# Output projection in pairs of 64-row matmuls with a bank each, the two banks added by VectorE

## The chip, the cores and the metric

The kernel runs on all 8 cores of one Trainium2 chip. The metric is the device time in microseconds of the slowest core; lower is better. Each core computes a quarter of one of the two sequences, 2048 rows, and no core waits for another.

## The reference

One layer of attention and a feed-forward part that both read the same normalised rows:

```python
xn = _layernorm(x)                                  # x: 2 x 8192 x 1024, float32
q = xn @ q_w.T + q_b
xd = conv(xn, conv_w, stride 2, kernel 3, per channel) + conv_b
k, v = xd @ k_w.T + k_b, xd @ v_w.T + v_b           # 4096 rows each
att = softmax(q k^T / sqrt(64))                     # 16 heads
attn = (att v) @ out_w.T + out_b
h = gelu(rms_norm(xn) @ ternary(w_up).T)            # 4096 wide
ffn = rms_norm(h) @ ternary(w_down).T
y = x + attn + ffn
```

The part that is changed is `(att v) @ out_w.T`, and the addition that makes y.

## The kernel before

The program of each engine is written out by hand, with semaphores between the engines. It has three stages.

In the first, up to about 414 us, the rows are normalised, transposed, convolved and multiplied by the weights of q, k and v; q, k and v go to DRAM.

In the second, up to about 1800 us, TensorE goes through 32 blocks (8 groups of two heads by 4 tiles of 512 query rows). A cycle of the loop at lines 1261 to 1280 takes two chunks of 128 keys: `scores` (L1137, L1139), `values` (L1158) and the sums of the denominators (L1167). `scores` is a pair of matmuls of 64 contracted rows each, one for each head, which read partitions 0 to 63 and 64 to 127 and write two banks. Between them stand the matmuls of the feed-forward part, `up` (L1219) and `down` (L1235). ScalarE does the exponentials (L682). VectorE copies the sums of a block out of PSUM (L924, L928), takes the reciprocal (L936), multiplies (L939) and writes the block into attnT with the bias of v (L941). The feed-forward part plus x and out_b goes to y_sc in DRAM, a tile of 128 rows at a time (the store is L514).

The third stage is the one that is changed. attnT holds att v transposed: 8 groups of 128 features in the partitions, 2048 rows in the free dimension. owT holds the transposed weights of the output projection in the same 8 groups. A call `out_rows(i)` makes half a tile, here called a row i: tile tt = i // 2 of 128 output rows, and 512 of its 1024 columns. It is 8 matmuls (L1254), one for each group, of 128 contracted rows and 512 columns, which accumulate in one of four PSUM banks, ps[i % 4]. ps[0] to ps[3] are free from the last exponential on. Row i from 4 on waits for v_out of row i - 4.

VectorE adds the bank to the same half of a buffer yt (L1025). There are four such buffers of 128 x 1024 float32, yt[t % 4] for tile t. SP loads them from y_sc (L369), the first four at once when the last store to y_sc has landed, each later one when the store of the tile that had the buffer has landed (semaphores d_y). When both halves of a tile are added, POOL issues its store to y (L549). So a buffer goes round: load, two adds, store, next load.

The banks ps[4] and ps[5] are pNum and pDen, the accumulators of a block; VectorE's copies L924 and L928 of the last block are the last that read them, and v_raw and v_den count these. ps[6] and ps[7] serve the feed-forward part and `spread` (L1184).

Of the kernel before, what the change touches and what calls it, by code (L numbers as in the profile page):

```python
# [15 lines left out]
S, NQ, D, H, F = 8192, 2048, 1024, 16, 4096  # L16
CKV, QTS = 512, 512
G = D // 128
# [19 lines left out]
NBLK = G * NQT  # L38
# [78 lines left out]
def build_nc():  # L117
# [25 lines left out]
    def sb(name, shape, dt, scope=es):  # L143
        return scope.enter_context(nc.sbuf_tensor(name, shape, dt))

    def sem(name):
        return es.enter_context(nc.semaphore(name))

    def sems(name, n):
        return [sem(f"{name}{i}") for i in range(n)]  # L150
# [43 lines left out]
    attnT = sb("attnT", [128, G * NQ], BF16)  # L194
# [10 lines left out]
    owT = sb("owT_sb", [128, G * D], BF16)  # L205
    yt = [sb(f"yt{i}", [128, D], F32) for i in range(4)]
# [15 lines left out]
    ps = [pW[i // 2][:, (i % 2) * 512:(i % 2) * 512 + 512] for i in range(8)]  # L222
# [25 lines left out]
    v_raw, v_den, v_rcp, v_num, v_att = (sem(n) for n in ("v_raw", "v_den", "v_rcp", "v_num", "v_att"))  # L248
# [4 lines left out]
    d_ob, d_ow, d_xo2, d_yp = sem("d_ob"), sem("d_ow"), sems("d_xo2", 2), sems("d_yp", 2)  # L253
    p_up, a_g, a_sq, v_acc, p_ss, a_l2, a_e2, v_rms, v_r2 = (
        sem(n) for n in ("p_up", "a_g", "a_sq", "v_acc", "p_ss", "a_l2", "a_e2", "v_rms", "v_r2"))
    g_xo, p_dn, v_y, p_out, v_out = (sem(n) for n in ("g_xo", "p_dn", "v_y", "p_out", "v_out"))
    d_yt, d_y = sems("d_yt", 4), sems("d_y", 4)

    SMALL = 7 * 16
# [457 lines left out]
    def dve_program(v):  # L717
# [303 lines left out]
        for i in range(2 * NOWN * QSUB):  # L1021
            t, half = divmod(i, 2)
            v.wait_ge(p_out, i + 1)
            v.wait_ge(d_yt[t % 4], 16 * (t // 4 + 1))
            v.tensor_add(yt[t % 4][:, half * 512:half * 512 + 512], ps[i % 4][:, 0:512],  # L1025
                         yt[t % 4][:, half * 512:half * 512 + 512]).then_inc(v_out, 1)

    def pe_program(t):
        t.wait_ge(d_small, SMALL)
# [2 lines left out]
        for g in range(G):  # L1032
            ins = t.transpose(pT[0][:, g * NOWN:(g + 1) * NOWN], nbuf[1][0:NOWN, g * 128:(g + 1) * 128],
                              ident_sb[0:NOWN, 0:NOWN])
# [205 lines left out]

        def out_rows(i):
            tt, half = divmod(i, 2)
            if i < 4:
                t.wait_ge(a_e, NBLK * KVG)
            else:
                t.wait_ge(v_out, i - 3)
            if i == 0:
                t.wait_ge(d_ow, 16)
                t.wait_ge(v_att, (G - 1) * NQT + 3)
            if i == 24:  # L1250
                t.wait_ge(v_att, NBLK)
            for dc in range(G):
                c = dc * NQ + tt * 128
                ins = t.matmul(ps[i % 4][:, 0:512], attnT[:, c:c + 128],  # L1254
                               owT[:, dc * D + half * 512:dc * D + half * 512 + 512],
                               start=(dc == 0), stop=(dc == G - 1))
            ins.then_inc(p_out, 1)

        scores(0)
# [22 lines left out]
        for i in range(2 * NOWN * QSUB):  # L1282
            out_rows(i)

    with nc.Block() as blk:
        blk.sync(sp_program)
        blk.gpsimd(pool_program)
        blk.vector(dve_program)
        blk.scalar(act_program)
        blk.tensor(pe_program)  # L1290
# [45 lines left out]
```

## Time and profile before

| what | us |
|---|---|
| median of 3 runs | 1870.56 |
| lowest, highest | 1866.38, 2010.73 |
| the profiled execution | 1868.04 |
| its span on the slowest core (core 0) | 1865.9 |
| spans of the 8 cores | 1845.1 to 1865.9 |
| PE busy (share of the span) | 1663.7 (89%) |
| ACT busy | 1391.8 (75%) |
| DVE busy | 756.8 (41%) |
| POOL busy | 165.2 (9%) |

PE is TensorE's matmuls, PEld its weight loads, DVE is VectorE, ACT is ScalarE, POOL is GpSimd and SP is SyncE. The span is the time from the first to the last instruction of one core; the device time of the execution lies a little over it. A busy share is a mean over stages that have different limits. A matmul's record is longer than the time it keeps the engine from the next one, since matmuls overlap in the pipeline: what counts is the time from start to start. A few records of matmuls can be missing.

### The profile page before, as it was taken

Reading aid. Unit: us, or ns where it says so; the run is one execution under the profiler, and the core shown is the slowest. Engines: PE = TensorE matmul, PEld = TensorE weight load, DVE = VectorE, ACT = ScalarE, POOL = GpSimd, SP = SyncE. Lnnn points to the kernel's source line nnn. Section 1 sums busy time; section 2 is a strip of 40 time slices with the busy share of each in tenths; the row PEclk is TensorE's granted clock in tenths of the full one; section 3 lists DMA queues with packets and bytes.
Section 4 is the critical chain, followed back from the end, with each engine's and each line's share of the span. In section 5 each row is a group of like instructions: output and inputs, shape, how many; then the busy total and the mean of one; then the engine's idle time right before and its main releaser. Section 6 shows DMA issues by size and latency. Waiting matters only on the chain.

```text
span 1865.9 us, 34668 instructions; the slowest of 8 cores (1845.1 to 1865.9 us)
## 1 busy us (share of the span) xinstructions
PE 1663.7 (89%) x12444; PEld 605.4 (32%) x12444; DVE 756.8 (41%) x972; ACT 1391.8 (75%) x1568; POOL 165.2 (9%) x207
## 2 busy tenths in 40 slices
PE   3777699993877988799999999999999999899998
PEld 2333345441222422222223422224322234222233
DVE  3427688744784758822112231122231123211223
ACT  2445487744886699998997699996799886799940
POOL 1111111120000000100100010010001100010001
PEclk9888899997999999999999999999999999899999
DMA  8944356188555555711200020020001100220037
GB/s 180 254 154 140 138 186 225 81 256 252 166 168 155 165 174 164 218 38 35 69 24 23 24 58 24 24 80 23 24 24 49 55 23 1 52 63 24 13 114 258
DMA packets 54506, 195.76 MB, mean 105 GB/s; under 512 B 6340, under 2 KB 12484, under 8 KB 52552
## 3 DMA queue, kind: packets, MB, share of 16 engines
q1 hardware_dynamic: 31384, 122.25, 20.8%
q0 software_dynamic: 22960, 71.31, 13.3%
q8 instruction: 106, 1.74, 0.4%
q14 instruction: 56, 0.46, 0.1%
HBM read 159.99 MB, written 41.94 MB: 108 GB/s over the span
## 4 chain that ended last, share of the span: by engine, by line
PE 68%; DMA 10%; ACT 8%; DVE 8%; issue 5%; SPq 0%; DVEq 0%; ACTq 0%; POOL 0%; POOLq 0%
PE pw L1235 14%; PE pw L1137 13%; PE pw L1219 12%; PE pw L1158 11%; ACT PTW L682 6%; DMA twb<-wupT 5%; PE pw L1167 4%; PE pw L1087 4%; PE pw L1075 3%; PE pw L1063 3%; DMA q_sc<-kst 2%; PE pt L1045 2%; PE pw L1184 1%; DMA yt<-y_sc 1%; DVE recs L936 1%
## 5 line engine op out<-in xcount | busy, mean ns | idle before, releaser
L682 ACT ACTIVATE PTW<-pw 128x1024 bf16<-128x1024 f32 x1024 | 1015.8, 1023 | 122.7 <-PE pw L1139 86.6
L1137 PE MATMUL pw<-attnT,ktg 64*128 64x512 bf16 x1024 | 398.5, 391 | 52.0 <-ACT PTW L682 50.5
L1139 PE MATMUL pw<-attnT,ktg 64*128 64x512 bf16 x1024 | 400.5, 393 | 0.0
L1158 PE MATMUL pw<-PTW,vg 128*32 128x512 bf16 x4096 | 321.8, 391 | 3.6 <-DVE rawb L924 2.1
L1235 PE MATMUL pw<-wdn,hT 128*128 128x512 fp8e4 x1024 | 283.6, 383 | 2.2 <-DVE recs L936 2.1
L1137 PEld LDWEIGHTS pw<-attnT,ktg 64*128 64x128 bf16 x1024 | 94.3, 93 | 476.0 <-issue 475.5
L1219 PE MATMUL pw<-xf,wup 128*128 128x512 bf16 x1024 | 224.0, 381 | 7.2 <-DVE recs L936 5.1
L1167 PE MATMUL pw<-PTW,ones_bf 128*32 128x512 bf16 x2048 | 202.8, 386 | 0.0
L924 DVE COPY rawb<-pw 128x512 f32<-128x512 f32 x32 | 22.1, 691 | 310.6 <-PE pw L1158 310.6
L1219 PEld LDWEIGHTS pw<-xf,wup 128*128 128x128 fp8e4 x1024 | 99.9, 98 | 130.4 <-issue 12.6
L688 ACT ACTIVATE hT<-pw 128x512 bf16<-128x512 f32 x128 | 76.1, 597 | 85.1 <-PE pw L1219 85.0
L992 DVE SCALAR_TENSOR_TENSOR twb<-pw,r2t,twb 128x512 f32<-128x512 f32 x32 | 24.0, 749 | 267.3 <-PE pw L1235 267.3
L936 DVE RECIPROCAL recs<-pw 128x512 f32<-128x512 f32 x32 | 107.4, 3356 | 61.5 <-PE pw L1184 61.5
L1075 PE MATMUL pw<-xdT,kwT_sb 128*128 128x512 bf16 x512 | 118.8, 390 | 10.2 <-DVE xdT L797 7.2
L1087 PE MATMUL pw<-vwT_sb,xdT 128*128 128x512 bf16 x512 | 121.0, 387 | 0.0
L1235 PEld LDWEIGHTS pw<-wdn,hT 128*128 128x128 bf16 x1024 | 71.2, 98 | 120.4 <-issue 83.7
L974 DVE TENSOR_TENSOR hacc<-hacc,hsq 128x1024 f32<-128x1024 f32 x56 | 68.6, 1225 | 101.4 <-ACT hsq L697 101.1
L1158 PEld LDWEIGHTS pw<-PTW,vg 128*32 128x32 bf16 x4096 | 62.2, 95 | 127.0 <-issue 127.0
L805 DVE TENSOR_REDUCE asum<-twb 128x1 f32<-128x1024 f32 x64 | 77.4, 1217 | 63.1 <-DMA twb<-wupT 50.0
L1139 PEld LDWEIGHTS pw<-attnT,ktg 64*128 64x128 bf16 x1024 | 94.2, 93 | 0.0
L1045 PE MATMUL pt<-ident_sb,nbuf 128*128 128x128 bf16 x512 | 46.5, 244 | 47.1 <-ACT nbuf L586 43.7
L613 ACT ACTIVATE vst<-pw 128x512 bf16<-128x512 f32 x64 | 38.1, 595 | 59.5 <-PE pw L1087 59.5
(97 smaller groups left out, 1379.7 us busy)
## 6 DMA issues: line engine op xcount, KB each, us to landing
twb<-wupT SPq DMA_DIRECT2D x64, 512.0 KB, 5.6
twb<-wdnT SPq DMA_DIRECT2D x64, 512.0 KB, 4.6
xbuf<-x_rot SPq DMA_DIRECT2D x14, 2048.0 KB, 11.4
kt_sc<-kst POOLq DMA_DIRECT2D x16, 512.0 KB, 8.9
vp_sc<-vst POOLq DMA_DIRECT2D x16, 512.0 KB, 5.1
twb<-x_rot SPq DMA_DIRECT2D x16, 512.0 KB, 3.5
y_sc<-twb POOLq DMA_DIRECT2D x16, 512.0 KB, 2.9
yt<-y_sc SPq DMA_DIRECT2D x16, 512.0 KB, 6.1
```

What stands on the lines that cost most here:

```text
L682: s.activation(PTW[n % NPT][:, :], pW[n % 2][:, :], AF.Exp, bias=0.0, scale=SCALE).then_inc(a_e, 1)
L805: v.tensor_reduce(asum[:, j:j + 1], twb[b][:, :], axis=AX.X, op=ALU.add, apply_absolute_value=True).then_inc(v_abs, 1)
L936: v.reciprocal(recs[:, :], aux_bank(CPB * (blk + 1) + 1)[:, 0:QTS]).then_inc(v_rcp, 1)
L1045: ins = t.transpose(pT[k % 2][:, g * 128:(g + 1) * 128], nbuf[u % 2][:, a * D + g * 128:a * D + (g + 1) * 128], ident_sb[:, :])
L1075: ins = t.matmul(acc[r % 6][:, 0:512], kwT[:, ic * D + og * 128:ic * D + og * 128 + 128], xdT[n % 2][:, ic * CKV:(ic + 1) * CKV], start=(i ...
L1087: ins = t.matmul(acc[r % 6][:, 0:512], xdT[n % 2][:, c:c + 128], vwT[:, ic * D + half * 512:ic * D + half * 512 + 512], start=(ic == 0), s ...
L1137: t.matmul(pW[n % 2][:, 0:QTS], ktg[0:64, kc * 128:(kc + 1) * 128], attnT[0:64, col:col + QTS], start=True, stop=True)
L1139: t.matmul(pW[n % 2][:, 512:512 + QTS], ktg[64:128, kc * 128:(kc + 1) * 128], attnT[64:128, col:col + QTS], start=True, stop=True).then_in ...
L1158: ins = t.matmul(pNum[quad * 32:quad * 32 + 32, 0:QTS], vg[:, kc * 128 + quad * 32:kc * 128 + quad * 32 + 32], PTW[n % NPT][:, hd * 512:hd ...
L1167: ins = t.matmul(pDen[quad * 32:quad * 32 + 32, 0:QTS], ones_bf[:, :], PTW[n % NPT][:, hd * 512:hd * 512 + QTS], start=(r == 0), stop=(r = ...
L1219: ins = t.matmul(pF[q % 2][:, 0:QTS], wup8[:, dc * F + fc * 128:dc * F + fc * 128 + 128], xf[:, dc * QTS:(dc + 1) * QTS], start=(dc == 0), ...
L1235: ins = t.matmul(pF[q % 2][:, 0:512], hT[:, col:col + 128], wdn8[:, fc * D + half * 512:fc * D + half * 512 + 512], start=(fc == 0), stop= ...
```

## The change

`out_rows(i)` splits each of its matmuls in two. The first contracts partitions 0 to 63 of attnT and owT, the second partitions 64 to 127, and each accumulates over the 8 groups in a bank of its own, ps[2 * (i % 3)] and ps[2 * (i % 3) + 1]. Three such pairs of banks take turns: ps[0] and ps[1], ps[2] and ps[3], ps[4] and ps[5]. Row 2 therefore waits for the last v_raw and v_den, and row i from 3 on for v_out of row i - 3. VectorE adds the first bank to the half of yt, waits for that add by a new semaphore v_out0, and adds the second bank. v_out is raised by the second add. Loads, stores, the four yt buffers and all that stands ahead of this stage stay as they are.

```diff
@@ -1022,8 +1022,10 @@
             t, half = divmod(i, 2)
             v.wait_ge(p_out, i + 1)
             v.wait_ge(d_yt[t % 4], 16 * (t // 4 + 1))
-            v.tensor_add(yt[t % 4][:, half * 512:half * 512 + 512], ps[i % 4][:, 0:512],
-                         yt[t % 4][:, half * 512:half * 512 + 512]).then_inc(v_out, 1)
+            rows = yt[t % 4][:, half * 512:half * 512 + 512]
+            v.tensor_add(rows, ps[2 * (i % 3)][:, 0:512], rows).then_inc(v_out0, 1)
+            v.wait_ge(v_out0, i + 1)
+            v.tensor_add(rows, ps[2 * (i % 3) + 1][:, 0:512], rows).then_inc(v_out, 1)
@@ -1240,10 +1242,13 @@
         def out_rows(i):
             tt, half = divmod(i, 2)
-            if i < 4:
+            if i == 0:
                 t.wait_ge(a_e, NBLK * KVG)
-            else:
-                t.wait_ge(v_out, i - 3)
+            if i == 2:
+                t.wait_ge(v_raw, NBLK)
+                t.wait_ge(v_den, NBLK)
+            if i >= 3:
+                t.wait_ge(v_out, i - 2)
...
             for dc in range(G):
                 c = dc * NQ + tt * 128
-                ins = t.matmul(ps[i % 4][:, 0:512], attnT[:, c:c + 128],
-                               owT[:, dc * D + half * 512:dc * D + half * 512 + 512],
-                               start=(dc == 0), stop=(dc == G - 1))
+                for h in range(2):
+                    ins = t.matmul(ps[2 * (i % 3) + h][:, 0:512], attnT[h * 64:h * 64 + 64, c:c + 128],
+                                   owT[h * 64:h * 64 + 64, dc * D + half * 512:dc * D + half * 512 + 512],
+                                   start=(dc == 0), stop=(dc == G - 1))
             ins.then_inc(p_out, 1)
```

On TensorE, the rows 1 to 4 of the third stage stand like this in the kernel before. A line with a wait is the first matmul of a row i; a_e counts the exponentials, v_out the adds.

```order
4762 L1254 MATMUL pw<-owT_sb,attnT 128x512 [waits a_e]
4763 L1254 MATMUL pw<-owT_sb,attnT 128x512 x7
4764 L1254 MATMUL pw<-owT_sb,attnT 128x512 [waits a_e]
4765 L1254 MATMUL pw<-owT_sb,attnT 128x512 x7
4766 L1254 MATMUL pw<-owT_sb,attnT 128x512 [waits a_e]
4767 L1254 MATMUL pw<-owT_sb,attnT 128x512 x7
4768 L1254 MATMUL pw<-owT_sb,attnT 128x512 [waits v_out]
4769 L1254 MATMUL pw<-owT_sb,attnT 128x512 x7
```

In the changed kernel, TensorE's rows 0 to 4 are these. The first line is the `spread` of the last block.

```order
4759 L1186 MATMUL pw<-denb,half_f 128x512 [waits v_den,v_y,v_rcp]
4760 L1260 MATMUL pw<-owT_sb,attnT 128x512 [waits a_e,d_ow,v_att]
4761 L1260 MATMUL pw<-owT_sb,attnT 128x512 x31
4762 L1260 MATMUL pw<-owT_sb,attnT 128x512 [waits v_raw,v_den]
4763 L1260 MATMUL pw<-owT_sb,attnT 128x512 x15
4764 L1260 MATMUL pw<-owT_sb,attnT 128x512 [waits v_out]
4765 L1260 MATMUL pw<-owT_sb,attnT 128x512 x15
```

A row has 16 matmuls in place of 8, and the first wait for v_out stands ahead of row 3, where it stood ahead of row 4.

On VectorE, the last block's operations and the first adds of the third stage stand like this before.

```order
839 L936 RECIPROCAL recs<-pw 128x512 [waits p_sum]
840 L939 TENSOR_TENSOR rawb<-rawb,recs 128x512 [waits v_rcp,v_raw]
841 L941 TENSOR_SCALAR attnT<-rawb,vb_sb 128x512 [waits v_num]
842 L1025 TENSOR_TENSOR yt<-pw,yt 128x512 [waits p_out,d_yt0] x2
```

In the changed kernel they are these; the first two tiles are shown.

```order
841 L941 TENSOR_SCALAR attnT<-rawb,vb_sb 128x512 [waits v_num]
842 L1026 TENSOR_TENSOR yt<-pw,yt 128x512 [waits p_out,d_yt0]
843 L1028 TENSOR_TENSOR yt<-pw,yt 128x512 [waits v_out0]
844 L1026 TENSOR_TENSOR yt<-pw,yt 128x512 [waits p_out,d_yt0]
845 L1028 TENSOR_TENSOR yt<-pw,yt 128x512 [waits v_out0]
846 L1026 TENSOR_TENSOR yt<-pw,yt 128x512 [waits p_out,d_yt1]
```

Behind each add of a first bank (L1026) stands one of the second bank (L1028), which waits for the first.

## Rows read from the trace of the kernel before

**Rows 1.** Spans and granted TensorE clock of the cores
```profile
core 0: 1865.9 us, clock 0.958
...
core 2: 1861.4 us, clock 0.960
core 3: 1845.1 us, clock 0.963
```

**Rows 2.** Groups, core 0, 1797 to 1866: line, engine, shapes, count | busy, mean | idle before
```profile
L1254 PE MATMUL pw<-owT_sb,attnT 128*128 128x512 bf16 x256 | 55.6, 379 | 0.2 <-DVE yt L1025 0.2
...
L1025 DVE TENSOR_TENSOR yt<-pw,yt 128x512 f32<-128x512 f32 x32 | 21.1, 688 | 33.1 <-DMA yt<-y_sc 30.0 <-PE pw L1254 2.9
```

**Rows 3.** Window, core 0: PE, PEld, DVE, ACT, POOL busy, granted clock, DMA share, GB/s
```profile
1810.00:1820.00 10.00, 10.00 (x48) 4.51 (x47) 3.91 (x7) 0.00 (x0) 1.60 (x3) 1.00 0.94 336
```

**Rows 4.** Chain that ended last, core 0: start, length, what
```profile
1800.84 2.85 DMA y_sc<-twb
...
1815.43 0.70 DVE yt L1025
...
1816.67 6.86 DMA y<-yt
...
1823.60 7.04 DMA yt<-y_sc
...
1832.58 5.76 DMA y<-yt
...
1838.40 6.40 DMA yt<-y_sc
...
1852.14 6.64 DMA yt<-y_sc
```

**Rows 5.** Timeline, core 0, start and end of the stage: start, length, instruction
```profile
1800.93 7.07 PE L1254 MATMUL pw<-owT_sb,attnT 128*128 128x512 bf16 x32
...
1807.35 1.29 DVE L1025 TENSOR_TENSOR yt<-pw,yt 128x512 f32<-128x512 f32 x2 [1.32 <-DMA yt<-y_sc]
...
1808.18 48.51 PE L1254 MATMUL pw<-owT_sb,attnT 128*128 128x512 bf16 x224 [0.18 <-DVE yt L1025]
...
1860.73 0.53 POOL L549 DMA_DIRECT2D y<-yt  x1 [4.58 <-DVE yt L1025]
```

**Rows 6.** Timeline, core 0: the first two pairs of scores, TensorE
```profile
414.41 0.37 PE L1137 MATMUL pw<-attnT,ktg 64*128 64x512 bf16 x1 [0.94 <-ACT vst L613]
414.42 0.39 PE L1139 MATMUL pw<-attnT,ktg 64*128 64x512 bf16 x1
414.64 0.37 PE L1137 MATMUL pw<-attnT,ktg 64*128 64x512 bf16 x1
```

**Rows 7.** Timeline, core 0, VectorE: last copy, and an operation that needs the last result
```profile
1798.96 0.68 DVE L928 COPY denb<-pw 128x512 f32<-128x512 f32 x1
...
1804.73 0.69 DVE L939 TENSOR_TENSOR rawb<-rawb,recs 128x512 f32<-128x512 f32 x1 [0.17 <-DVE recs L936]
1805.54 0.49 DVE L941 TENSOR_SCALAR attnT<-rawb,vb_sb 128x512 bf16<-128x512 f32 x1
```

**Rows 8.** Core 2: timeline and windows around TensorE's stall (columns as rows 3)
```profile
1795.73 6.42 PE L1254 MATMUL pw<-owT_sb,attnT 128*128 128x512 bf16 x29
1804.50 7.67 PE L1254 MATMUL pw<-owT_sb,attnT 128*128 128x512 bf16 x26 [2.35 <-DVE yt L1025]
...
1804.00:1808.00 4.00, 3.50 (x9) 1.32 (x10) 2.24 (x4) 0.00 (x0) 1.07 (x2) 0.59 0.97 395
1808.00:1812.00 4.00, 3.95 (x18) 1.78 (x18) 1.68 (x3) 0.00 (x0) 0.53 (x1) 0.98 0.68 238
```

**Rows 9.** Timeline, core 0: a pair of scores ahead of another shape
```profile
1780.05 0.39 PE L1139 MATMUL pw<-attnT,ktg 64*128 64x512 bf16 x1
1780.37 0.61 PE L1235 MATMUL pw<-wdn,hT 128*128 128x512 fp8e4 x2
```

**Rows 10.** Timeline, core 3: the stage's matmuls
```profile
1782.25 55.42 PE L1254 MATMUL pw<-owT_sb,attnT 128*128 128x512 bf16 x256
```

More of the change, by code:

```diff
@@ L255, in build_nc @@
         sem(n) for n in ("p_up", "a_g", "a_sq", "v_acc", "p_ss", "a_l2", "a_e2", "v_rms", "v_r2"))
-    g_xo, p_dn, v_y, p_out, v_out = (sem(n) for n in ("g_xo", "p_dn", "v_y", "p_out", "v_out"))
+    g_xo, p_dn, v_y, p_out, v_out0, v_out = (sem(n) for n in ("g_xo", "p_dn", "v_y", "p_out", "v_out0", "v_out"))
     d_yt, d_y = sems("d_yt", 4), sems("d_y", 4)
```

## The prediction

> **What bounds the kernel now.** I read the views in this order: the spans of all cores, the groups of instructions of the stretch that holds the output projection, a window of 10 us in it, the timeline of its start and end, the chain of waits, and then every place in which the trace already shows pairs of 64-row matmuls, dependent adds and a stalled TensorE. Core 0 is the slowest, 1865.9 us of span [rows 1]; the profiled execution took 1868.04 us, so 2.1 us lie around the span, and the median shown, 1870.56 us, is 2.5 us above this one execution. All sums are made against 1868.04. The changed stage begins at 1800.93 and fills the last 65 us. In it TensorE is busy 55.6 us with 256 matmuls, waits 0.2 us for VectorE, and so gives a row (8 matmuls of 512 columns) in 55.6/32 = 1.74 us; VectorE has 32 adds of 688 ns, and its 33.1 us of idle time end with a load of yt in 30.0 us and with TensorE in only 2.9 [rows 2]. From 1810 to 1820 the DMA queues are busy for 0.94 of the time at 336 GB/s and the granted clock is 1.00, the higher level of 2.4 GHz [rows 3]. So three things run beside each other with nearly the same length: TensorE (done at 1808.18 + 48.51 = 1856.7 [rows 5]), the DMA queues, and a loop around the four yt buffers. The chain shows the loop: the second add of tile 3 at 1815.43, its store 6.86 us, the load of tile 7 into that buffer 7.04, adds, store 5.76, load of tile 11 6.40, adds, store, load of tile 15 6.64 [rows 4]. It ends with the last two adds, the store's issue at 1860.73, and a store that lands with the span's end, 5.17 us later [rows 5]. TensorE is not late there, but by only some 2 us.
>
> **The matmuls: 256 become 512.** Each matmul of 128 contracted rows becomes two of 64, on the two halves of the array and into two banks. The question is whether the two run together. The scores have this shape already: the lower half starts at 414.41, the upper at 414.42, and the next pair, with other weights, at 414.64 [rows 6]. So a pair takes 0.23 us, against 0.217 for a full matmul (55.6/256), and a row becomes 8 x 0.23 = 1.84 us. Over 32 rows that is 3.2 us more; the lower end is 0 (0.217 a pair). The weight loads double to 512 and lie under the matmuls as those of rows 6 do. The change of shape between pairs and full matmuls happens once, at the entry.
>
> The Trainium skill, "TensorEngine Tiling (Array Packing)", section "Instruction Overhead", gives each matmul about 60 cycles of overhead. By that rule, an estimate from the page, 256 more instructions at 2.4 GHz would be 6.4 us more. The rows show the second half 0.01 us behind the first, so in this case the trace hides most of it. The sum goes by the rows.
>
> **The adds: 32 become 64, and the second waits for the first.** The second add of a row reads what the first wrote, with a wait on v_out0. Two independent adds take 1.29 us from start to end, so the second starts 0.60 us behind the first [rows 5]; an operation that needs the other's result starts 0.81 us behind it (1804.73 to 1805.54) [rows 7]. A row is then 0.81 + 0.60 = 1.41 us of VectorE, 45 us for all, still under TensorE's 59; VectorE doesn't become the bound. From start to the end of its second add a row takes 0.81 + 0.70 = 1.51 us, where it was 0.70. A tile of two rows takes 0.81 + 0.60 + 0.81 + 0.70 = 2.92 us from its load to its last add, where it was 1.29 [rows 5]: 1.63 us more in which its buffer is held. Behind the new wait on VectorE stand only later adds; POOL's store and TensorE's next row wait for them.
>
> **The banks: a lead of four rows becomes one of three.** Row i used to wait for the add of row i-4; it now waits for both adds of row i-3. The extra wait of row 2 for the last v_raw and v_den costs nothing: the later of those copies starts at 1798.96 [rows 7], and row 2 comes after 1804. But the first load of yt comes late, and the add of row 0 starts at 1807.35 whatever TensorE does [rows 5]. Before, row 4 was ready at 1807.9 and stalled 0.18 us. Now row 3 is ready at 1800.93 + 3 x 1.84 = 1806.45 and may start at 1807.35 + 1.51 + 0.13 = 1808.99 (0.13 is what lies between the end of the first add, 1808.05, and row 4 at 1808.18): a stall of 2.5 us.
>
> What such a stall does to the clock is seen on core 2, whose first load came late: TensorE stood 2.35 us, and the granted clock was 0.59 of full speed in the next 4 us and 0.98 in the 4 after, that is, partly at the lower level of 1.2 GHz [rows 8]. It lost 4 x 0.41 + 4 x 0.02 = 1.7 us. On core 0, with a stall of 0.18, no such dip shows. I take the 1.7, since the stall to come is nearest to core 2's, and keep 0 as the lower end.
>
> **The sum.** Rows 3 to 31 are 29 x 1.84 = 53.4, so TensorE's last row ends at 1808.99 + 53.4 + 1.7 = 1864.1. From there: 0.29 us until the add starts (as between 1808.18 + 4 x 1.74 = 1815.14, the end of row 7, and its add at 1815.43 [rows 4, 5]), 1.51 for the two adds, 0.55 until the store is issued and 5.17 until it lands: 1871.6, which is 5.7 us over the 1865.9 of before. Without the loss of clock it is +4.0, with 0.217 a pair as well +1.1.
>
> The other path is the loop of buffers. At least the last tile's 1.63 us are seen: +1.6. At most every transfer of the chain keeps its length: tile 3's last add would end at 1808.99 + 5 x 1.84 + 1.7 + 0.29 + 1.51 = 1821.7 in place of 1816.13, 5.6 later, and the tiles 7, 11 and 15 add 1.63 each: +10.5. Between the two I stay near the lower: a store takes 2.85 us when alone (the one to y_sc) and 5.76 to 6.86 in the loop [rows 4], so the transfers mostly wait for each other, and what is held back for one is given to the next. Core 2 says the same: its stage ran from 1795.73 to 1861.4 (the records of three first matmuls are missing, so up to 0.7 more), 65.7 to 66.4 us against 65.0 of core 0, although its TensorE had stood and slowed [rows 1, 8]. So TensorE's path decides, +5.7 us, and this case's own range is +4.0 to +10.5.
>
> **Rivals.** (a) The two halves run one after the other in a long row of pairs. Then there are 512 x 0.217 = 111 us of matmuls, TensorE ends at 1912.0, and with the 7.52 us behind it (0.29 + 1.51 + 0.55 + 5.17) the span is 1919.6: 1921.7 us, 2.9% slower. It speaks for it that the trace shows two pairs in a row only in rows 6, never eight that accumulate. Against it: those two starts are 0.01 us apart in each of these pairs. It decides once a pair takes more than about 0.37 us: 1800.93 + 256 x 0.37 + 7.52 + 2.1 = 1905, 2% up.
> (b) A pair is held up for 0.1 us, as where the shape changes: a pair of scores at 1780.05 is followed by the next kind only at 1780.37, 0.32 us [rows 9]. 256 x 0.32 = 81.9, end of TensorE at 1882.8, span 1890.4: 1892.5 us. Against it stand the 0.23 of rows 6.
> (c) The clock falls again and again: with three banks each late load could stall TensorE, as the chain's loads that land at 1830.6, 1844.8 and 1858.8 [rows 4]. Three more stalls of 2.35 + 1.7 us would give 12 us more, 1886. Against: after the first stall TensorE runs 4.5 us later, so the loads find it less far ahead. The Trainium skill, "TensorE: Matmul & The Clock Gate", section "A second HAM failure mode: psum-queue depth-cycling", describes a kernel in which waits between groups of matmuls for banks make the clock fall over and over. By that rule this rival would be what happens.
> (d) TensorE's delay is small (0.217 a pair, no fall of clock), and the transfers set the end: only the last tile's 1.63 shows, 1869.7 us.
> (e) Not slower at all: the stage is set by how the cores' transfers meet, and a later first store separates loads from stores. Core 3 had the stage in 62.9 us (1782.25 to 1845.1) against 65.0 [rows 1, 10], while few other cores were in theirs; 2.1 us less would be 1865.9. It decides if the DMA share stays over 0.95 and TensorE doesn't stall. It also needs TensorE to stay ahead, which the first add at 1807.35 forbids.
> That the change makes the matmuls cheaper is not a case: a full matmul has its 0.217 already, and half the array for the same columns can't be less.
>
> **From cases to numbers.** A measurement of this kernel can tell about 2% from no change. Forecast 0.57, (a) 0.07, (b) 0.05, (c) 0.09, (d) 0.16, (e) 0.06. The predicted time is 1868.04 + 5.7 = 1873.8 us. The range goes from just under (d) to over (c), 1867.5 to 1888.0; outside are (a), (b) and most of (e), under 0.2. Only (a) and a bad mixture of (b) and (c) is slower by over 2% (above 1905.4): 0.08. No case is 2% faster; 0.01 for what I don't see. The rest, 0.91, is within 2%.
>
> **What would show it.** In the profile after: 512 matmuls with the two of a pair 0.01 us apart and pairs 0.22 to 0.23 apart (otherwise a or b); one stall of TensorE of 2 to 3 us ahead of row 3 and a lower clock behind it on most cores; the last row of TensorE 7 or 8 us later than before; 64 adds, the second 0.8 us behind the first; VectorE's idle time ended by TensorE far more often than in rows 2. The forecast is wrong if the chain at the end still runs through loads and stores only (then d), or if TensorE stalls at several tiles (then c).

## The result

The changed kernel is slower, by an amount inside the 2% that count as no change: the ratio to the kernel before is 1.0041, with a 95% interval of 1.0028 to 1.0054, which on 1868 us is 7.7 us (5.2 to 10.1). The median of its 16 runs is 1877.33 us, against 1867.19 us of 16 runs of before; the medians hold all runs, also slow ones in which the cores of one die show a lower granted clock (5 of the changed kernel's 16, at 2002 to 2091 us), and the ratios are of the fast runs alone. The profiled execution took 1878.8 us, with a span of 1877.3 us on core 4.

The profiled execution is 10.8 us longer than the one of before, but not all of that is shown to belong to the change. These are the groups of instructions of core 4, from 1806 us on, which answer to [rows 2].

```profile
L1260 PE MATMUL pw<-owT_sb,attnT 64*128 64x512 bf16 x512 | 57.7, 384 | 2.7 <-DVE yt L1028 2.7
...
L1028 DVE TENSOR_TENSOR yt<-pw,yt 128x512 f32<-128x512 f32 x32 | 22.1, 692 | 3.3
L1026 DVE TENSOR_TENSOR yt<-pw,yt 128x512 f32<-128x512 f32 x32 | 22.0, 688 | 12.7 <-DMA yt<-y_sc 8.5 <-PE pw L1260 4.1
```

VectorE now has 64 adds and idles 12.7 us ahead of the first adds, where it was 33.1; 4.1 us of that end with TensorE, so its share grew from a tenth to a third. The 3.3 us ahead of the second adds are the wait for the first, 0.1 us each. The timeline of the same core shows the start of the stage, as [rows 5] and [rows 7] do of before.

```profile
1807.70 5.35 PE L1260 MATMUL pw<-owT_sb,attnT 64*128 64x512 bf16 x48
...
1813.91 0.69 DVE L1026 TENSOR_TENSOR yt<-pw,yt 128x512 f32<-128x512 f32 x1 [1.22 <-DMA yt<-y_sc]
1814.70 0.69 DVE L1028 TENSOR_TENSOR yt<-pw,yt 128x512 f32<-128x512 f32 x1
1815.31 0.68 DVE L1026 TENSOR_TENSOR yt<-pw,yt 128x512 f32<-128x512 f32 x1
1815.54 43.46 PE L1260 MATMUL pw<-owT_sb,attnT 64*128 64x512 bf16 x384 [2.49 <-DVE yt L1028]
...
1859.21 8.84 PE L1260 MATMUL pw<-owT_sb,attnT 64*128 64x512 bf16 x80 [0.20 <-DVE yt L1028]
...
1868.93 0.69 DVE L1026 TENSOR_TENSOR yt<-pw,yt 128x512 f32<-128x512 f32 x1 [1.64 <-DMA yt<-y_sc]
...
1872.37 0.53 POOL L549 DMA_DIRECT2D y<-yt  x1 [3.98 <-DVE yt L1028]
```

Three rows are 48 matmuls in 5.35 us, then TensorE stands 2.49 us until the second add of row 0 is done. The second add starts 0.79 us behind the first, and the next first add 0.61 behind that. At the end TensorE is done at 1859.21 + 8.84 = 1868.05, and VectorE waits until 1868.93 for the load of the last tile. The granted clock (the third number from the right) falls behind this stall and not again on this core. Between the windows from 1815 and from 1820 a line gives the 1 us that lies between them:

```profile
1815.00:1819.00 4.00, 3.46 (x22) 1.65 (x24) 3.67 (x6) 0.00 (x0) 0.53 (x1) 0.71 0.71 273
1819.00:1820.00 1.00, 1.00 (x8) 0.43 (x6) 0.69 (x1) 0.00 (x0) 0.00 (x0) 0.50 0.71 291
1820.00:1830.00 10.00, 10.00 (x96) 5.30 (x94) 7.25 (x11) 0.00 (x0) 1.60 (x3) 0.99 0.74 238
1830.00:1840.00 10.00, 10.00 (x96) 5.32 (x94) 7.20 (x11) 0.00 (x0) 1.60 (x3) 1.00 0.92 257
1850.00:1860.00 10.00, 9.80 (x90) 4.84 (x88) 7.28 (x12) 0.00 (x0) 1.41 (x3) 1.00 0.94 302
```

Core 4 is the quietest of the eight. All stall ahead of row 3, for 2.3 to 3.7 us, and the clock falls behind that on all but core 1, whose stall was 2.42 us. But TensorE also stalls at later rows: core 4 stands 0.2 us more, the other seven 1.1 to 3.5 us more in all. On core 3 it looks like this, with no fall of the clock:

```profile
1839.09 12.26 PE L1260 MATMUL pw<-owT_sb,attnT 64*128 64x512 bf16 x112 [2.45 <-DVE yt L1028]
...
1838.00:1842.00 4.00, 2.91 (x28) 1.60 (x30) 3.69 (x7) 0.00 (x0) 0.53 (x1) 1.00 0.70 194
1842.00:1846.00 4.00, 4.00 (x41) 2.05 (x38) 3.58 (x6) 0.00 (x0) 0.53 (x1) 1.00 0.82 335
```

The chain that ended last, on core 4, answers to [rows 4]:

```profile
1815.54 10.51 PE pw L1260 x80
...
1828.26 4.76 DMA y<-yt
1833.08 6.09 DMA yt<-y_sc
...
1842.70 5.44 DMA y<-yt
1848.20 5.45 DMA yt<-y_sc
...
1857.18 5.78 DMA y<-yt
1863.02 5.82 DMA yt<-y_sc
1868.93 0.70 DVE yt L1026
...
1871.12 0.70 DVE yt L1028
```

It is the same loop around one yt buffer, the tiles 3, 7, 11 and 15. From the landing of a load to the issue of the store it takes 3.5 us, 1868.9 to 1872.4, where before it took 1.9 (1858.8 to 1860.7). The transfers did not get longer: 4.76 to 6.09 us, against 5.76 to 7.04. On this core the whole delay is there at tile 3 already: its store starts 1828.26 - 1807.70 = 20.6 us after the first matmul of the stage, where on core 0 of before it was 1816.67 - 1800.93 = 15.7, and the last store is issued after 64.7 us, where it was 59.8. The three turns of the loop between these stores take 44.1 us in both kernels, so what the longer holds add is made up by shorter transfers. On 7 of the 8 cores the first add of the last tile starts 0.1 us behind the landing of its load; on core 1 it comes 2.3 us later.

To take the noise of the rest of the kernel out, I compare the length of the last stage on all 8 cores, from the start of the first matmul of the projection to the end of the core's span. For core 4 after it is 1877.3 - 1807.7 = 69.6 us.

| kernel | stage by core 0 to 7, us | mean |
|---|---|---|
| before | 64.9 67.1 66.1 62.9 66.1 63.5 65.3 64.7 | 65.1 |
| changed | 72.5 69.9 70.1 71.5 69.6 70.3 72.4 69.4 | 70.7 |

The stage grew by 5.6 us in the mean. The spread of the cores leaves about 0.7 us of uncertainty (one standard error) on this difference. The other part of the 10.8 us is that the stage began at 1807.7 on core 4 and at 1800.9 on core 0 of before, behind code that the change doesn't touch; the begins lie between 1782 and 1801 on the cores of before and between 1786 and 1808 on those of after.

### The profile page after: what moved, and what is told of

The parts are those of the page before. It is cut to its first block, busy times and chain, and to the rows that moved or that the text cites. A ratio compares the mean times of both kernels' runs of the same rounds, so it can differ in the third digit from the quotient of the medians.

```text
span 1877.3 us, 35185 instructions; the slowest of 8 cores (1855.6 to 1877.3 us)
## 1 busy us (share of the span) xinstructions
PE 1662.0 (89%) x12641; PEld 609.2 (32%) x12700; DVE 779.0 (41%) x1004; ACT 1391.8 (74%) x1568; POOL 164.9 (9%) x207
## 4 chain that ended last, share of the span: by engine, by line
PE 67%; DMA 12%; DVE 8%; ACT 7%; issue 5%; DVEq 0%; ACTq 0%; SPq 0%; POOL 0%; POOLq 0%
PE pw L1237 14%; PE pw L1139 13%; PE pw L1221 11%; PE pw L1160 11%; ACT PTW L682 5%; DMA twb<-wupT 5%; PE pw L1169 4%; PE pw L1089 4%; PE pw L1077 3%; PE pw L1065 2%; DMA q_sc<-kst 2%; PE pt L1047 1%; PE pw L1186 1%; DVE recs L936 1%; DMA xbuf<-x_rot 1%
```

## The experiments

Theories after the result. **Hold:** the second, dependent add holds each yt buffer longer, and the loop of four buffers passes this on. **Lead:** TensorE's lead of three rows makes it stall. **Pairs:** the split of the matmuls itself costs. All stages given are means of the 8 cores of one profiled execution; ratios are to the kernel before on the same chip.

### Full matmuls into two banks (e1)

```diff
-                for h in range(2):
-                    ins = t.matmul(ps[2 * (i % 3) + h][:, 0:512], attnT[h * 64:h * 64 + 64, c:c + 128],
-                                   owT[h * 64:h * 64 + 64, dc * D + half * 512:dc * D + half * 512 + 512],
-                                   start=(dc == 0), stop=(dc == G - 1))
+                ins = t.matmul(ps[2 * (i % 3) + dc % 2][:, 0:512], attnT[:, c:c + 128],
+                               owT[:, dc * D + half * 512:dc * D + half * 512 + 512],
+                               start=(dc < 2), stop=(dc >= G - 2))
```

> The 512 matmuls of 64 rows become 256 of 128 rows again; even groups go to the first bank of a pair, odd groups to the second. Banks, waits and both adds stay as in the changed kernel. If the split of the matmuls costs nothing (my theory after the result: a pair takes as long as one full matmul), the stage lasts as in the changed kernel, about 70.7 us in the mean of the cores, and the time is 1.003 to 1.005 of before. If the split itself costs (rival), the stage falls back towards 65 us and the time to 1.000 to 1.002.

The stage is 70.6 us, the ratio 1.003 (1.0011 to 1.005): with 256 matmuls of full height it is as long as with 512 halves. The split costs nothing that can be measured.

### One bank, lead of three (e2)

```diff
-            if i < 4:
+            if i < 3:
                 t.wait_ge(a_e, NBLK * KVG)
             else:
-                t.wait_ge(v_out, i - 3)
+                t.wait_ge(v_out, i - 2)
...
-                ins = t.matmul(ps[i % 4][:, 0:512], attnT[:, c:c + 128],
+                ins = t.matmul(ps[i % 3][:, 0:512], attnT[:, c:c + 128],
```

> The kernel before with three single banks instead of four: only the lead of TensorE over the adds is shorter. If the lead is what costs, TensorE stalls about 1.9 us ahead of row 3 and the stage is 2 to 4 us longer than the 65.1 us of before (ratio 1.001 to 1.002); if the held buffers (two dependent adds) are what costs, the stage stays within 1.5 us of before (ratio 1.000 to 1.001).

The stage is 65.4 us, against 65.1, the ratio 1.001 (0.9994 to 1.0026). TensorE does stall, ahead of row 3 for 1.5 to 3.5 us, and on the slowest core, core 6, 5.3 us in all. The second line is VectorE on core 3:

```profile
L1254 PE MATMUL pw<-owT_sb,attnT 128*128 128x512 bf16 x256 | 56.2, 379 | 5.3 <-DVE yt L1025 5.3
...
L1025 DVE TENSOR_TENSOR yt<-pw,yt 128x512 f32<-128x512 f32 x32 | 22.0, 691 | 34.1 <-PE pw L1254 27.1 <-DMA yt<-y_sc 7.0
```

The shorter lead alone is not seen in the stage. It is seen on TensorE: its last matmul ends 58.8 us after its first, where it was 56.5, and on six of the eight cores the last add now waits for it (on core 3, VectorE's idle time ends with TensorE in 27.1 of 34.1 us). The stall used up the time by which TensorE was early before, and hardly more.

### Four pairs of banks (e3)

```diff
-            if i >= 3:
-                t.wait_ge(v_out, i - 2)
+            if i == 3:
+                t.wait_ge(v_rcp, NBLK)
+                t.wait_ge(v_y, 8 * NOWN)
+            if i >= 4:
+                t.wait_ge(v_out, i - 3)
```

and `i % 4` in place of `i % 3` in the banks.

> The changed kernel with four pairs of banks, so that the lead is four rows as before; both adds stay. If the lead is what costs, the stage falls from 70.7 to 65 to 67 us (ratio about 1.001) and the stall ahead of a row shrinks to 0.8 us or less. If the second add's hold on the buffers is what costs, it stays at 69 us or more (ratio 1.003 to 1.004).

The stage is 68.9 us, the ratio 1.004 (1.002 to 1.0059). By its ratio it is as slow as the changed kernel. By its stage it falls just short of the 69 us that the theory of the hold set, and is 3.8 us over before. The stall ahead of row 4 is 0.57 to 0.69 us on six cores, as expected, and 2.45 and 3.0 us on two whose first add came late. The 1.9 us from here to the changed kernel are only twice their uncertainty of 0.9 (this kernel's cores lie between 66.5 and 72.6 us), so that the lead has a part with four buffers is likely, not shown.

### One add left out (e4)

```diff
-            v.tensor_add(rows, ps[2 * (i % 3)][:, 0:512], rows).then_inc(v_out0, 1)
-            v.wait_ge(v_out0, i + 1)
-            v.tensor_add(rows, ps[2 * (i % 3) + 1][:, 0:512], rows).then_inc(v_out, 1)
+            v.tensor_add(rows, ps[2 * (i % 3)][:, 0:512], rows).then_inc(v_out, 1)
```

> The changed kernel without the second add: the sum over partitions 64 to 127 is left out of y. Pairs of matmuls and three pairs of banks stay. If the second add is what costs, the stage falls to 65 to 67 us (ratio 1.000 to 1.001); if the lead of three rows or the pairs cost, it stays at 68 us or more (ratio 1.002 and more).

The stage is 65.1 us, the same as before, and the ratio 1.0009 (0.9993 to 1.0025). Without the second add the pairs and the lead of three are both free; what they cost in the changed kernel, if anything, they cost only together with it.

The stores show where each kernel loses its time. The first column is the issue of tile 3's store, from the first matmul on, the second the three turns of its buffer until the last tile's store is issued, the third that store until the end (means of 8 cores, from the rows of L549 and the spans):

| kernel | tile 3's store, us | three turns, us | last store, us | stage, us |
|---|---|---|---|---|
| before | 16.0 | 44.0 | 5.1 | 65.1 |
| changed | 20.5 | 45.1 | 5.1 | 70.7 |
| e1, two adds, lead of three | 20.6 | 44.9 | 5.1 | 70.6 |
| e3, two adds, lead of four | 18.4 | 45.5 | 5.0 | 68.9 |
| e2, one add, lead of three | 18.2 | 42.2 | 5.0 | 65.4 |
| e4, one add, lead of three | 17.8 | 42.2 | 5.0 | 65.1 |

A kernel with one add that is 1.8 to 2.2 us late at tile 3 makes it up in the three turns, which shrink to 42.2 us; TensorE alone needs 24 x 1.73 = 41.5 for these 24 rows (1.73 is 55.4/32, from i1 below). With two adds the turns stay at 45. Between e3 and e4, which differ by 0.6 us at tile 3, that is about 3.2 us, where three longer holds of 1.63 us are 4.9.

### Six yt buffers, with and without the change (g1, g2)

The space of an unused pad of 2 x 1024 float32 a partition gives two more buffers.

```diff
-    yt = [sb(f"yt{i}", [128, D], F32) for i in range(4)]
-    sb("pad_o", [128, 2 * D], F32)
+    yt = [sb(f"yt{i}", [128, D], F32) for i in range(6)]
```

and `t % 6` for `t % 4` in the uses of yt, d_yt and d_y.

> The changed kernel with six yt buffers in place of four; adds, banks and matmuls stay. If the second add costs because a buffer is held longer in the loop of load, adds, store, next load, two more buffers take that away: the stage falls from 70.7 to 65 to 67 us (ratio at most 1.001). If the transfers' own rate or VectorE's time sets it, the stage stays at 69 us or more (ratio 1.003 and more).

> The kernel before with six yt buffers. By the theory of the loop of buffers the stage of before is also set by it in part, and falls from 65.1 to 62 to 64 us, where TensorE's end and one add and store behind it (about 55.6 + 7 us) become the bound: ratio 0.998 to 0.999. If the DMA queues' rate sets it: no change, 1.000.

The changed kernel falls from 70.7 to 67.0 us (ratio 1.0015, 0.9997 to 1.0032), the kernel before from 65.1 to 62.8 (1.0001, 0.9984 to 1.0018). The stages moved as the theory of the loop says, 3.7 and 2.3 us; both ratios lie a little above what was written, and the ratio of g2 doesn't show its 2.3 us, which is 0.12% and inside its interval. But 4.2 us are still between the two, and they are not the loop's. In g1 TensorE stalls only once on every core, ahead of row 3 (2.3 to 4.3 us), and from its last matmul to the end of the stage there are 7.1 us, 7.3 on one core, just the two adds, the issue and the store: here its path sets the stage. Its last matmul ends after 59.9 us, where g2's ends after 56.4, and the last row's second add is the rest.

### Early loads, with and without the change (g3, h2)

```diff
             if t == 0:
                 e.wait_ge(p_up, FG * NOWN)
+            if t < 4:
+                e.wait_ge(d_yp[t % 2], 16 * (t // 2 + 1))
+            if t == 4:
                 for b in range(2):
                     e.wait_ge(d_yp[b], 16 * NOWN * QSUB // 2)
```

The semaphores d_yp count the stores to y_sc.

> The kernel before, with the loads of tiles 0 to 3 issued as soon as their own rows of y_sc are stored and the buffers are free, not after the last store to y_sc. The first add then starts as soon as row 0 is there, about 2 us into the stage in place of 6.4, and 2 MB of the stage's 16.8 MB leave it. If the loop or the rate of transfers sets the end: 3 to 6 us less, ratio 0.997 to 0.998. If TensorE's 55.6 us and what follows bound it: at most 2.5 us less.

> The changed kernel with four buffers and the first four loads early. The first adds no longer wait for a load, so the stall ahead of row 3 falls from about 2.6 to 1.7 us and 2 MB leave the stage; but each buffer is still held 1.63 us longer. By the theory of the loop the stage stays 4 to 5 us over the kernel before with the same edit (g3), at a ratio of 1.000 to 1.002. If the late first load was the main cost, it is within 2.5 us of g3: 0.999 or less.

Before with early loads: 63.1 us, ratio 0.9981 (0.9965 to 0.9997), though its stage fell by 2.0 us and not by 3 to 6. That is the size written for a TensorE that bounds, but the cores still spread from 61.5 to 65.4, so the transfers do too. The first add comes 5.0 us into the stage and not 2, since VectorE has the last block to finish. Changed with early loads: 67.1 us, 1.0024 (1.0009 to 1.004); the stall ahead of row 3 is 1.18 us on every core. The difference is 3.9 us, a tenth under the 4 to 5 expected. The ratio lies a little over the range written. So the late first load is not the main cost either.

### Both (g4, h1)

The edits of the last two sections together, with the first six loads early.

> The kernel before with both: six buffers and the first six loads early. TensorE then bounds the stage: 55.6 us, then 0.3 for the wait, 0.7 for the add, 0.55 for the issue and 3 to 5 for the store, so 60 to 62.5 us in place of 65.1: ratio 0.997 to 0.9985. If the store and load rates of all cores together bound it, it stays at 63 us or more.

> The changed kernel with six buffers and the first six loads early. By the theory that the change costs (1) the second add's hold on the buffers, (2) the late first load behind a lead of three rows and (3) 0.8 us at the last tile, only the wait of row 3 for VectorE's last block (about 1.7 us) and (3) are left: 2.5 us over the same kernel without the change (g4), all cores nearly alike; ratio 0.9985 to 1.0005. If the pairs or the adds cost anywhere else, it is 4 us or more over g4.

The kernel before with both edits has 61.5 to 61.8 us on every core, the changed one 63.9 to 64.1. The ratios are 0.9983 (0.9969 to 0.9996) and 0.9995 (0.998 to 1.0009). The spread over the cores is gone, and in g4 VectorE waits for nothing but TensorE, here on core 2:

```profile
L1027 DVE TENSOR_TENSOR yt<-pw,yt 128x512 f32<-128x512 f32 x32 | 21.9, 691 | 29.3 <-PE pw L1256 29.3
```

With the transfers out of the way the change costs 2.2 us, where 2.5 were expected. The timeline of h1 on core 0 shows where the first part lies:

```profile
1797.68 5.36 PE L1262 MATMUL pw<-owT_sb,attnT 64*128 64x512 bf16 x48
...
1802.18 0.49 DVE L943 TENSOR_SCALAR attnT<-rawb,vb_sb 128x512 bf16<-128x512 f32 x1
1802.58 0.69 DVE L1028 TENSOR_TENSOR yt<-pw,yt 128x512 f32<-128x512 f32 x1
1803.37 0.69 DVE L1030 TENSOR_TENSOR yt<-pw,yt 128x512 f32<-128x512 f32 x1
...
1804.21 50.25 PE L1262 MATMUL pw<-owT_sb,attnT 64*128 64x512 bf16 x464 [1.18 <-DVE yt L1030]
```

VectorE comes to the first add only when the last block's work is done (L943), so row 3 still stalls 1.18 us. The 464 matmuls behind it run without a stop, 50.25 us.

### Four pairs of banks, six buffers, early loads (i1)

The edits of e3 and of g4 on the changed kernel.

> Four pairs of banks, both adds, six buffers, early loads: h1 with a lead of four rows. h1 lasts 63.9 us from its first projection matmul, g4 (one bank, one add) 61.7. If h1's 2.2 us are the stall ahead of row 3 (1.3 to 1.4) and the second add of the last row (0.8), this one has no stall and lasts 62.5 us on every core. If the pairs or the 32 more adds cost anything of their own, it stays above 63.

62.5 or 62.6 us on every core, as written (ratio 0.9962, 0.993 to 0.9995, from fewer runs of before, and not to be told from g4's). TensorE on core 0:

```profile
L1265 PE MATMUL pw<-owT_sb,attnT 64*128 64x512 bf16 x512 | 55.4, 376 | 0.0
...
L1028 DVE TENSOR_TENSOR yt<-pw,yt 128x512 f32<-128x512 f32 x32 | 22.0, 688 | 5.4 <-PE pw L1265 5.3
```

512 half matmuls in 55.4 us, without a wait, are 55.4/256 = 0.216 us a pair, as long as a full matmul (0.217 [rows 2]). What is left of the change, 0.8 us, is the last row's second add.

### A halved last store (h3)

```diff
+            for h in range(2):
+                e.wait_ge(v_out, 2 * t + 1 + h)
+                e.dma_start(out=sub_rows(y, u, SUB[j])[:, h * 512:h * 512 + 512],
+                            in_=yt[t % 6][:, h * 512:h * 512 + 512]).then_inc(d_y[t % 6], 16)
```

for the last tile of g4.

> The kernel before with six buffers and early loads (g4), and the last tile stored in two halves, each as soon as its add is done. In g4 nothing but TensorE, one add, and the last store stands at the end; half of that store's bytes leave 1.7 us earlier. 0.5 to 1.5 us less than g4 if the store's length goes with its bytes, nothing if it is a fixed delay: ratio 0.9975 to 0.9985.

61.1 to 61.3 us on every core, 0.5 us less than g4 in the stage, at the low end of what was written; the ratio, 0.9986 (0.9972 to 1.0), can't tell it from g4. Most of a store's time at the end does not go with its bytes.

## Why the prediction came out as it did

The total was close, +5.7 us forecast, +5.6 in the stage and +7.7 (5.2 to 10.1) in the time. In part that was luck: two steps on the way to it were wrong, with errors that cancelled.

- **The pairs, +3.2 us over 32 rows: wrong.** The two halves do run together, but a pair takes 0.216 us and not 0.23 (i1), and e1 shows no cost of the split. The 0.23 came from one pair at the start of a stage; the lower end of the bounds was the right value. The rule of the Trainium skill weighed there, of 60 cycles for each matmul ("TensorEngine Tiling (Array Packing)", "Instruction Overhead"), would have given 6.4 us by estimate; nothing of it is seen in i1's 512 matmuls.
- **The adds, right.** The second starts 0.79 us behind the first (0.81 forecast), the tile holds its buffer 1.6 us longer, and VectorE doesn't become the bound of the stage: it still idles in it, though from the first load on it works for some 6 us with hardly a pause (3.67 of 4 us from 1815 to 1819).
- **The stall ahead of row 3, right:** 2.49 us, 2.5 forecast. The clock falls behind it, to 0.71 of full speed in the window from 1815 to 1819, 0.50 from 1819 to 1820 and 0.99 from 1820 to 1830, which is 4 x 0.29 + 0.5 + 0.1 = 1.8 us, 1.7 forecast.
- **"TensorE's path decides": this step failed.** TensorE was done 1868.05 - 1807.70 = 60.4 us after its first matmul on core 4, where I had 1864.1 - 1800.9 = 63.2, and the load of the last tile came later than it, as on 7 of the 8 cores. The sign that I had named for being wrong, a chain that still runs through loads and stores at the end, is there. With 0.217 a pair the forecast's own sum for TensorE is 1808.99 + 29 x 1.74 + 1.7 + 7.52 = 1868.7, which is +2.8 and not +5.7, and g1, where this path alone sets the stage, has 67.0 us, +1.9. The rest of the +5.6 is the loop of buffers, which I had kept near its lower bound of +1.6.
- **How the loop does it.** The step from TensorE to the loop was nearer the truth in its upper case: tile 3 was to be 5.6 us late, and is 4.5 late in the mean, by the stall, the slower clock and the second adds. What I had wrong is that the transfers would give this back. With one add they leave room for it (e2, which confirms the reading of core 2 of before, and e4); with the hold 1.6 us longer a tile they don't, and the three turns take 45.1 us and not 42.2. They do give back most of the longer holds themselves, against before: +1.2 us in the three turns in the mean, nothing on core 4, where three times 1.63 would be 4.9. So the two errors, TensorE's path 3 us too long and the loop too cheap, cancelled. That the second add is what brings the 5.6 us, though pairs and lead stay, is shown by e4.
- **Rivals.** The serial halves (a) and the held-up pair (b) fell with the 0.216 us. (c) came by half: TensorE does stall again, 1.1 to 3.5 us in all on seven cores, but the clock did not fall a second time on any core of this execution, not even behind 2.45 us on core 3. By the rule of the Trainium skill, "TensorE: Matmul & The Clock Gate", "A second HAM failure mode: psum-queue depth-cycling", it would have fallen over and over; this trace doesn't agree, with 0.99 to 1.00 in the later windows of core 4 and 1.00 on core 3. It can fall twice: on core 0 of e1 it fell behind a stall of 2.43 us ahead of row 3 and again, 55 us into the stage, behind one of 2.66 us, to 0.57 in the next 4 us both times. (d) had the right path, the transfers and adds at the end, but counted the 1.63 us once, and left out that tile 3 comes late. (e) fell: no core of the changed kernel has a stage under 69.4 us.
- **What is settled and what isn't.** With six buffers and early loads the account closes: 61.7 + 0.8 (second add of the last row) = 62.5, measured 62.55; + 1.35 (row 3 of h1 was due at 1797.68 + 24 x 0.216 = 1802.86 and began at 1804.21) = 63.9, measured 63.9. With four buffers the 5.6 us split into 3.8 for the adds at a lead of four (e3) and 1.9 for the lead on top of them, the latter with an uncertainty of about 0.9. That the adds' 3.8 us come from the hold and not from the transfers meeting in another way, or from VectorE's time, is argued from the three turns, and from g1 and h1, where more room takes part of the cost away; it wasn't measured by itself, since no kernel held a buffer longer without work on VectorE.

## What to carry to other kernels

Before splitting a contraction over more banks, look at who empties them: the matmuls were free in both forms, and the whole price came with an add that makes TensorE wait once at the start and holds a buffer in a loop of load, add, store and load. Such a loop can pass a longer hold on at every turn (here about two thirds of it, e3 against e4) and keep a late start that it would else make up, so read the chain for turns before setting it to its lower bound. Where several paths have almost the same length, take the others out of the way in an experiment (here two more buffers and earlier loads): the cores then agree to 0.3 us, and a cost of 0.8 us can be read. The kernel before with those two edits (g4), at a ratio of 0.9983 (0.9969 to 0.9996), is faster than the kernel before by some 3 us.

## What was not expected of the hardware

Two matmuls of 64 rows into two banks keep the pace of one full matmul even when 256 such pairs follow each other with new weights each time: 55.4 us for 512. The length of a stall alone does not tell whether the clock falls behind it. It fell behind 2.49 us on core 4 of the changed kernel, but not behind 2.42 us on core 1, 2.45 us on core 3 (a later stall) or 1.18 us (h1), where the 50.25 us behind the stall hold 232 pairs at 0.217.
